# Layer 1 attention: gates by sigmoid, taps read from PSUM, the next step's front made inside the mixing

**Profiler page.** How to read it: one execution, slowest core, us unless ns; L and a number is a source line. 1 busy time by engine, 2 the same in 40 slices (tenths; PEclk the granted TensorE clock), 3 DMA queues, 4 the chain that set the end, 5 groups by cost and what they waited for, 6 DMA issues and landing times. The chain is left out here.

```text
span 781.3 us, 10144 instructions; the slowest of 8 cores (768.1 to 781.3 us)
## 1 busy us (share of the span) xinstructions
PE 631.2 (81%) x3724; PEld 551.5 (71%) x3724; DVE 460.0 (59%) x1014; ACT 379.5 (49%) x922; POOL 56.1 (7%) x42
## 2 busy tenths in 40 slices
PE   4689998999988975977986677967796766875997
PEld 3558997997976973856875566856695656864776
DVE  1484656646646232132197889898989898474331
ACT  1455674575484352132385557555755564343420
POOL 1100010001001002000000300030003000300000
PEclk9989999999999995889687998999899989879899
DMA  7730300300000001600259000030010001000400
GB/s 198 215 95 1 95 1 29 95 1 28 2 2 27 2 1 16 183 1 0 33 118 238 29 28 15 9 114 27 15 26 16 0 1 23 19 0 9 146 0 14
DMA packets 40381, 36.56 MB, mean 47 GB/s; under 512 B 15321, under 2 KB 30508, under 8 KB 40332
## 3 DMA queue, kind: packets, MB, share of 16 engines
q1 hardware_dynamic: 40332, 35.91, 16.9%
HBM read 35.65 MB, written 0.26 MB: 46 GB/s over the span
## 5 line engine op out<-in xcount | busy, mean ns | idle before, releaser
L2482 DVE SCALAR_TENSOR_TENSOR s_act_in<-s_pre,s_conv_all,s_act_in 128x256 f32<-128x256 f32 x144 | 78.0, 602 | 9.5 <-ACT s_act_in L2279 9.2
L1087 DVE SCALAR_TENSOR_TENSOR d_qkv<-d_pre,d_conv_all,d_qkv 128x256 f32<-128x256 f32 x144 | 61.9, 494 | 5.3 <-ACT d_qkv L948 4.9
L2123 PE MATMUL psum<-s_sq,s_lefts 128*128 128x128 f32 x224 | 40.3, 337 | 18.3 <-DVE s_sq L2590 13.2
L2123 PEld LDWEIGHTS psum<-s_sq,s_lefts 128*128 128x128 f32 x224 | 35.1, 230 | 23.9 <-issue 12.8
L2067 PE MATMUL psum<-s_pairs_level,s_uj 128*128 128x128 f32 x224 | 31.8, 282 | 23.9 <-DVE psum L2537 21.8
L720 PE MATMUL psum<-hT,h_w_in 128*128 128x256 f32 x192 | 46.6, 394 | 5.0 <-ACT d_v_tok L963 3.3
L780 PE MATMUL psum<-d_X,d_a_all 128*128 128x128 f32 x384 | 47.5, 277 | 2.9 <-ACT d_X L970 2.5
L1137 DVE COPY_PREDICATED d_X<-lower_pair_masks,psum 128x256 f32<-128x256 uint32 x40 | 19.8, 495 | 48.0 <-PE psum L810 48.0
L780 PEld LDWEIGHTS psum<-d_X,d_a_all 128*128 128x128 f32 x384 | 44.8, 192 | 4.2 <-issue 3.1
L2067 PEld LDWEIGHTS psum<-s_pairs_level,s_uj 128*128 128x128 f32 x224 | 27.5, 191 | 27.8 <-issue 15.9
L720 PEld LDWEIGHTS psum<-hT,h_w_in 128*128 128x128 f32 x192 | 36.6, 198 | 10.9 <-ACT d_v_tok L963 4.1
(11 more groups left out here) (370 smaller groups left out, 1457.3 us busy)
## 6 DMA issues: line engine op xcount, KB each, us to landing
ahead<-L_ffn_routed_w SPq DMA_DIRECT2D x2, 1408.0 KB, 15.3
h_w_in<-L_attn_wq SPq DMA_DIRECT2D x4, 512.0 KB, 6.7
h_w_in<-L_attn_wk SPq DMA_DIRECT2D x4, 512.0 KB, 7.7
h_w_in<-L_attn_wv SPq DMA_DIRECT2D x4, 512.0 KB, 8.6
h_w_o<-L_attn_wo SPq DMA_DIRECT2D x4, 512.0 KB, 4.0
h_w_in<-L_attn_Wk SPq DMA_DIRECT2D x4, 512.0 KB, 6.1
h_w_in<-L_attn_Ww SPq DMA_DIRECT2D x4, 512.0 KB, 7.2
h_w_in<-L_attn_Wq SPq DMA_DIRECT2D x4, 512.0 KB, 6.9
```

The lines of the kernel that those rows point to most:

```text
L1087: nc.vector.scalar_tensor_tensor(to, pre[:, w, h, tap:tap + T], conv_all[:, w, tap, m * HG + h:m * HG + h + 1], to, ALU.mult, ALU.add).the ...
L2123: last = nc.tensor.matmul(bank_of(r, l % 2), lefts[:, l, r, :], right_pair(aT[:, half * HG, :], r % 2 * P, BANK_KIND, l), start=True, stop ...
L2482: nc.vector.scalar_tensor_tensor(to, pre[:, p % 2, h, at:at + T], conv_all[:, min(w, V), m * HG + h, tap:tap + 1], to, ALU.mult, ALU.add). ...
```

**Old kernel.**

| what | before |
|---|---|
| time, median of 2 runs | 783.14 us (782.72 to 783.57) |
| the profiled execution | 783.32 us, span 781.3 us on core 3 (cores 768.1 to 781.3) |
| TensorE busy (matmul) | 631.2 us, 81% of the span |
| VectorE busy | 460.0 us, 59% |
| ScalarE busy | 379.5 us, 49% |
| GpSimd busy | 56.1 us, 7% |
| tap instructions of attention 1 on VectorE | 144, 78.0 us busy, mean 602 ns |
| left_end of the 4 steps starts (VectorE) | 430.6, then 509.00, then the last at 665.9 us |

**Task.**

```python
def short_conv(x, w):                       # 4 taps along the tokens
    xp = jnp.pad(x, ((0, 0), (K - 1, 0), (0, 0)))
    return jax.nn.silu(sum(xp[:, i:i + t] * w[:, i] for i in range(K)))
def step(carry, xs):
    Sk, Sv = carry
    q_t, k_t, v_t, w_t, g_t, b_t = xs
    gt = jnp.exp(g_t)
    bw = b_t[:, :, None] * w_t
    Sk = Sk * gt[:, :, None, :] + k_t[..., :, None] * bw[:, :, None, :]
    Sv = Sv * gt[..., None] + bw[..., None] * v_t[:, :, None, :]
    s = jnp.einsum('bhd,bhdm->bhm', q_t, Sk) * SCALE
    o_t = jnp.einsum('bhm,bhmd->bhd', jax.nn.softmax(s, axis=-1), Sv)
q, k, v, w = (short_conv(h @ W_, c_) for each; w uses cv)
w = l2norm(w);  g = log_sigmoid(h @ Wf1 @ Wf2);  beta = sigmoid(h @ Wb)
o = scan(step) ; gate = h @ Wg1 @ Wg2 + bg2
o = o * rsqrt(mean(o * o) + EPS) * norm_w * sigmoid(gate)
return o @ Wo
```

**Patch.**

- The taps read the projection in PSUM instead of a padded copy in SBUF (the copies, `take`, fall away; the taps become 1 to 3 tokens shorter). The order of the four projections is w, k, q, v instead of k, w, q, v.
- The decay gates are Sigmoid straight from PSUM instead of Abs, Exp, Ln, a VectorE step (`decays`) and Exp. The output gate is copied and then goes through Sigmoid instead of Exp, Ln, Exp.
- The sum of w's squares is made by ScalarE (Square) and TensorE (a column of ones) instead of a copy, a multiply and a reduction on VectorE.
- w, the pairs and V of step n + 1 are made inside the mixing of step n; the pairs are copied by ScalarE instead of VectorE.
- The left factors follow behind the mixing, between the pieces of the output's tail; one half of the output (`gate_output(1)`, `output(1)`) and the masks of the pairs move into the next levels.
- All taps but the last follow a level each: one in each of the six levels, none ahead of them.

```diff
-    ORDER = (K, W, Q, V)
-    IN_BANK = (6, 4, 6, 0)
+    ORDER = (W, K, Q, V)
+    IN_BANK = (2, 6, 2, 0)
+    FIRST_IN_BANK = (2, 6, 4, 0)
...
-                            decay_logits(n + 1)
-                        if ahead2 and l in (1, 3):
-                            project(0, n + 2, 6, (l // 2,))
+                        if ahead:
+                            if l == 0:
+                                decay_logits(n + 1)
+                            elif l == 3:
+                                turn_w(n + 1)
+                            elif l == NL - 2:
+                                multiply_pairs(n + 1)
+                                turn_v(n + 1)
...
+                def turn_w(m):
+                    pe.wait_ge(w_squared, m + 1)
+                    pe.wait_ge(conv_step, convolved(2, m))
+                    for i in range(U):
+                        h = i // HG * 2 + i % 2
+                        last = nc.tensor.matmul(c.psum[:, SUMS_BANK, i:i + 1], w_sq[:, h, place_of(h, i // 2 % 2)],
+                                                c.ones[:, 0:1], start=True, stop=True)
+                    last.then_inc(w_summed, 1)
+                    pe.wait_ge(gates_ready, 4 * m + 4)
+                    for i in range(U):
+                        last = nc.tensor.transpose(bank_of(i, 6), chunk(W, i), c.ident)
+                    last.then_inc(w_turned, 1)
+                def multiply_pairs(m):
+                    pe.wait_ge(silu_done, 4 * m + 3)
+                    pe.wait_ge(eps_added, m + 1)
+                    for i in range(U):
+                        last = nc.tensor.matmul(bank_of(i, 2), chunk(K, i), chunk(Q, i), start=True, stop=True)
+                    last.then_inc(pairs_done, 1)
+                def turn_v(m):
+                    pe.wait_ge(silu_done, 4 * m + 4)
+                    for i in range(U):
+                        last = nc.tensor.transpose(bank_of(i, 0), chunk(V, i), c.ident)
+                    last.then_inc(v_turned, 1)
...
-                            last = nc.tensor.transpose(view(c.psum[:, 6 + r // 2, :], r % 2 * 2 * P + i // HG, (2, P)),
-                                                       bw_tok[:, i, :], c.ident)
-                        last.then_inc(bw_turned, 1)
-                        if n is None:
-                            turn_k(m)
+                        turn_output(0, n)
+                    if ahead:
+                        pe.wait_ge(pairs_ready, m + 1)
+                        project(0, m + 1, (0,))
                     if n is not None:
-                        output(0)
-                        output(1)
+                        if m is not None:
+                            pe.wait_ge(bwT_ready, m + 1)
+                        turn_output(1, n)
+                    if ahead:
+                        project(0, m + 1, (1,))
+                    if n is not None:
+                        output(0, n)
+                    if m is None:
+                        output(1, n)
+                        return
+                    pe.wait_ge(k_ready, m + 1)
+                    if n is None:
+                        pe.wait_ge(zeros_set, 1)
+                    for half in range(2):
+                        nc.tensor.matmul(c.psum[:, half, :], zeros16[:, :],
+                                         zeros16[:, :].unsqueeze(1).broadcast_to([P, HG, P]), start=True, stop=True)
+                    turn_lefts(m, NL - 1)
...
-                def take(p, m, bank):
-                    if 4 * m + p >= 2:
-                        act.wait_ge(conv_step, convolved(p - 2, m))
-                    act.wait_ge(projected, 4 * m + p + 1)
-                    nc.scalar.activation(pre[:, p % 2, :, PAD:PAD + T], c.banks(bank, 2, T), ACT.Copy
...
                 def first_tap(p, m):
-                    w = ORDER[p]
-                    act.wait_ge(pre_ready, 4 * m + p + 1)
+                    w, bank = ORDER[p], in_bank(p, m)
+                    act.wait_ge(projected, 4 * m + p + 1)
                     for h in range(HG):
-                        last = nc.scalar.activation(conv_in(w)[:, h, :], pre[:, p % 2, h, PAD:PAD + T], ACT.Copy,
+                        last = nc.scalar.activation(act_in[:, w, h, :],
+                                                    c.psum[:, bank + h // 2, (h % 2) * T:(h % 2 + 1) * T], ACT.Copy,
                                                     scale=conv_all[:, min(w, V), m * HG + h, TAPS - 1:TAPS])
                     last.then_inc(first_tap_done, 1)
+                def square_w(m):
+                    act.wait_ge(silu_done, 4 * m + 1)
+                    nc.scalar.activation(w_sq, act_in[:, W, :, :], ACT.Square).then_inc(w_squared, 1)
+                def w_rnorm_of(m):
+                    act.wait_ge(eps_added, m + 1)
...
                 def gates(m):
-                    steps = g_temp[:, :, :].rearrange("p u n -> p (u n)").rearrange("p (h t) -> p h t", h=HG)
-                    act.wait_ge(g_ready, m + 1)
-                    nc.scalar.activation(firsts[:, 0:2, :, 0], steps[:, 0:2, 1:P + 1], ACT.Exp).then_inc(gates_ready, 1)
-                    nc.scalar.activation(firsts[:, 2:4, 0:P - 1, 0], steps[:, 0:2, P + 1:T], ACT.Exp).then_inc(gates_ready, 1)
...
-                def decay_logs(m):
+                    steps = c.banks(GATE_BANK, 2, T)
                     act.wait_ge(g_lin_done, m + 1)
-                    nc.scalar.activation(g_temp[:, :, :], c.banks(2, 2, P), ACT.Abs).then_inc(g_abs, 1)
-                    act.wait_ge(g_abs, 2 * m + 1)
-                    nc.scalar.activation(g_temp[:, :, :], g_temp[:, :, :], ACT.Exp, scale=-1.0).then_inc(g_abs, 1)
-                    act.wait_ge(g_abs, 2 * m + 2)
-                    nc.scalar.activation(g_temp[:, :, :], g_temp[:, :, :], ACT.Ln, bias=1.0).then_inc(g_log, 1)
+                    nc.scalar.activation(firsts[:, 0:2, :, 0], steps[:, 0:2, 1:P + 1], ACT.Sigmoid).then_inc(gates_ready, 1)
+                    nc.scalar.activation(firsts[:, 2:4, 0:P - 1, 0], steps[:, 0:2, P + 1:T], ACT.Sigmoid
+                                         ).then_inc(gates_ready, 1)
+                    nc.scalar.activation(firsts[:, 0:2, :, 1], steps[:, 2:4, P - 1:T - 1], ACT.Sigmoid
+                                         ).then_inc(gates_ready, 1)
+                    nc.scalar.activation(firsts[:, 2:4, 1:P, 1], steps[:, 2:4, 0:P - 1], ACT.Sigmoid
+                                         ).then_inc(gates_ready, 1)
                 def mixing(n, ahead):
-                    act.wait_ge(gate_exp, n + 1)
-                    nc.scalar.activation(gate[:, :, :], gate[:, :, :], ACT.Ln, bias=1.0).then_inc(gate_log, 1)
-                    act.wait_ge(gate_log, n + 1)
-                    nc.scalar.activation(gate[:, :, :], gate[:, :, :], ACT.Exp, scale=-1.0).then_inc(gate_ready, 1)
+                    act.wait_ge(gate_copied, n + 1)
+                    for h in range(HG):
+                        last = nc.scalar.activation(gate[:, h, :], gate[:, h, :], ACT.Sigmoid,
+                                                    bias=bias_all[:, n * HG + h:n * HG + h + 1])
+                    last.then_inc(gate_ready, 1)
                     if ahead:
-                        decay_logs(n + 1)
-                        silus(n + 1, 0, 3)
-                        if n + 2 < STEPS:
-                            take(0, n + 2, 6)
-                        silus(n + 1, 3, 4)
-                        nc.scalar.preload_act_table_set(EXP_LN)
+                        act.wait_ge(grown, 2 * (NL - 1) * n + 2)
+                        gates(n + 1)
+                        silus(n + 1, 0, 1)
+                        square_w(n + 1)
+                        silus(n + 1, 1, 4)
+                    nc.scalar.preload_act_table_set(EXP_LN)
+                    if ahead:
+                        w_rnorm_of(n + 1)
                     act.wait_ge(grown, 2 * (NL - 1) * (n + 1))
                     nc.scalar.activation(halves(a_start_T[:, 0, :], 0, BANK_KIND, NL - 1, 0, 2),
                                          halves(aT[:, HG, :], 0, BANK_KIND, NL - 1, 0, 2), ACT.Copy
                                          ).then_inc(a_start_copied, 1)
                     if ahead:
-                        gates(n + 1)
+                        take_pairs(n + 1)
+                        take_v(n + 1)
+                def take_v(m):
+                    act.wait_ge(v_turned, m + 1)
+                    nc.scalar.activation(v_tok[:, m % 2, :, :], c.banks(0, 2, P), ACT.Copy).then_inc(v_ready, 1)
+                def take_pairs(m):
+                    act.wait_ge(pairs_done, m + 1)
+                    nc.scalar.activation(pairs[:, :, :], c.banks(2, 2, P), ACT.Copy).then_inc(pairs_ready, 1)
...
                 def convolve(k, m):
-                    p, step = k // TAPS, k % TAPS
-                    w, tap = ORDER[p], TAPS - 1 - step
-                    if step == 1:
+                    p, shift = k // TAPS, k % TAPS
```

(129 more changed lines are left out.)

405 lines of the change are left out of this document (179 added, 226 removed).

**Estimate beforehand.** VectorE was taken to bound attention behind the mixing. Gains of 24 us there, 9 us in levels and softmax and 5 us in the first front sum to 38 us (745 us); less 3 us gives 748 us, range 732 to 768.

**Outcome.** Change in run time: -3.1%.

The changed kernel takes 758.4 us (median of 9 runs, 755.7 to 758.7) beside 781.8 us for the kernel before on the same chip; the ratio is 0.969 with a 95% interval of 0.968 to 0.971, so it is 3.1% or about 23 us faster. The profiled execution took 755.9 us with a span of 754.1 us on core 7 (cores 744.6 to 754.1).

What follows compares the result with a forecast made beforehand.

Steps and rivals of the forecast that it cites:

- The stretch behind the mixing: From where VectorE runs with few waits behind the mixing to TensorE's start on the left factors: 8 us less, three times.
- fills the place of the decay step: In the mixing on VectorE: the multiply of w, about 1.2 us, moves in where the decay step was.
- new waits in the new order: Behind the mixing: about 2 us of waits for TensorE and ScalarE vanish, but new ones come between left factors and tail.
- the other side's mechanism: TensorE's 4 us and ScalarE's Ln and Exp join the mixing's chain, taps no faster, left factors wait: about 785 us; slower 0.03.
- Taps from PSUM: In the levels: taps slowed while GpSimd masks (3.48 us for four, 1.66 once quiet) are spared part, 3 us per step.
- lost places: Two groups of taps lose their place ahead of the levels, which costs 1.5 us per step.
- Softmax: In softmax the output gate and the copy of V's projection no longer hold up ScalarE and TensorE: about 1.5 us.
- The first front: The first step's front, without w's squares and with early gates, gives another 5 us, once.
- an extra table load: A possible additional table load of ScalarE per step, for which 3 us are taken off the whole gain.

**Why the prediction was right, and where it was off.**

The prediction of 748 us (732 to 768) named the right direction and the right stretch; the kernel took 758.4 us, so the gain was 23 us where 35 were forecast. One step failed outright, several sizes were off, and that the time still came out in the range is partly luck. Per step the prediction counted 8 us gained behind the mixing, nothing lost in it, and 3 us gained in levels and softmax, 11 us. Measured were 10.2 us, 4.1 us lost, and 1.3 us, so 7.4 us: a gain that was set too small paid for half of a loss that was not seen.

In what follows left_end is the pair of VectorE instructions that ends the left factors, with which the levels of a step can begin; own_mix is the reduction at the start of the mixing; a step is the time from one left_end to the next, and there are three such distances.

The main cause of the gain is a shorter step: 78.4 us became 70.8 to 71.5 us, three times. Four parts of the change make it together; with all four undone the step was 78.2 to 78.8 us again. The largest of them is that the taps read PSUM. With a copy in SBUF put back for them the step was 75.3 us, 4.5 us longer, and the kernel took 768.2 us where the changed one would take 754 on that chip; with GpSimd's masks then cut to an eighth, the step was 71.8 us. So 3.5 of these 4.5 us are VectorE's taps being held up by GpSimd. Second comes w's norm on TensorE together with the work on w, pairs and V inside the mixing: 3.6 us per step when both are undone (TensorE's order there differed a little too), but 1.0 us when only the norm is put back on VectorE, and at most 0.9 us when only the place is undone. Third comes putting the left factors between the pieces of the output's tail: 2.6 us per step. These add to 10.7 us, more than the 7.6 us gained, so they overlap.

These are prices in the changed kernel. Against the kernel before, the gain shows elsewhere: from the first block product to left_end 12.0 us are saved, while left_end to own_mix, where the faster taps stand, takes 0.5 us more. With all four parts undone it took 36.7 us from left_end to own_mix, 4.3 us more than before the change, as taps, masks and half of the gated output had been moved there. So the taps from PSUM pay for the work that was moved in beside them.

- **The stretch behind the mixing falls from 23.5 to about 15 us.** The mechanism was right and its size too small: from the first block product to TensorE's turn of left_end it fell to 13.3 us, 10.2 us less where 8 were forecast. The prediction expected new waits in the new order; with the left factors put behind the tail VectorE waited 2.3 us there, and in the changed kernel 0.4 us, where the kernel before had 2.8 us.
- **The multiply of w "fills the place of the decay step" in the mixing, at no cost.** This is the step that failed. The mixing grew from 23.1 to 27.2 us, about 12 us over three steps. The sum put TensorE's part at nothing: its sums of w's squares (3.41 us) and w's turn (1.95 us) stand in the chain between two levels, at a granted clock of 0.50, and VectorE waits 4.30 us. All its waits in the mixing grew from 2.2 to 6.0 us, which is nearly the whole of the growth. The prediction had named this work only as the other side's mechanism, as "some 4 us"; it came true for the mixing, and not for the kernel. With w, pairs and V moved back behind the mixing the kernel took 749 to 752 us, no slower than the 754 us of the changed one on that chip: the mixing fell to 21.3 us and the stretch behind it rose to 16.3 to 17.9 us.
- **Taps from PSUM give 3 us per step, less 1.5 us for lost places.** The mechanism was right and both sizes were too small. Undone, they cost 4.5 us. The two groups that used to run ahead of the levels, beside TensorE's first products, now stand between levels at about 1.65 us each, 3.3 us. So about 1.2 us are left of the two terms, where 1.5 were forecast. From TensorE's first turn to own_mix the step gained 1.3 us (31.8 to 30.5 us), with half of the gated output and the masks now in it.
- **Softmax gives 1.5 us.** Not borne out as a gain of its own: levels and softmax together, from left_end on, went from 32.4 to 32.9 us, and what softmax alone gave was not parted from it.
- **The first front gives 5 us.** About right: from the first tap to left_end it took 41.5 us before and 37.1 us after on core 7, 41.6 and 35.1 us on core 3. It comes from what was not among the four parts: with these undone it still took only 36.1 to 36.7 us.
- **3 us for an extra table load.** The load is there, three of 1.28 us in a mixing instead of two. VectorE's long wait in that mixing was for TensorE, so no cost of the load shows; no run took it out.

One term stood in no sum, the last step, in which no taps are left to be made faster. On core 7 three steps and the first front gave 23.0 + 4.4 = 27.4 us, and its end of attention came 23.3 us earlier: its first tap was 0.4 us later, and its last step was 3.7 us longer than before (57.7 us against 54.0 from left_end to the next block's statistics). The clock alone doesn't explain it: the granted clock was 0.85 there and 0.86 in the kernel before. Core 3 took 54.1 us at 0.92, no less than before at the lower clock. Why the last step grew is open; the masks and half of the gated output were moved into it too.

Four taps from SBUF beside a mask of GpSimd took 2.28 to 3.61 us, four from PSUM beside the same mask 1.65 us, and four from SBUF with the mask cut to 0.32 us took 1.66 to 1.73 us. The Trainium skill, SBUF — State Buffer, section "Who interferes with whom", says that a VectorE instruction with two inputs in SBUF contends with a GpSimd instruction that reads SBUF, while one with at most one such input, outside the modes that use both of VectorE's ports, does not. This case's traces agree.

What stays open: the Sigmoid gates, the pairs copied by ScalarE and the masks moved into the levels were not parted from each other; together they give nothing per step beside the four parts, and with the rest of what stays they shorten the first front. How much of the mixing's growth is the clock was not tried: TensorE's sums and w's turn took 3.41 and 1.95 us at a granted clock of 0.50 inside the mixing, and 1.84 and 1.07 us at 1.00 when they stood behind it.

**What to carry to other kernels.**

Look at which of VectorE's operands lie in SBUF while GpSimd works: an input left in PSUM can be worth more than the copy that it saves (3.5 of 4.5 us per step here). Work moved from a full stretch into a "free" one joins the chain of that stretch on every engine that it touches, so price it on the engine that the others wait for there. And undo parts in pairs as well as singly: two parts that cost 1.0 us or less when undone alone cost 3.6 us per step together.

**What was not expected of the hardware.**

- The same 16 matmuls of 128x128 by one column took 3.41 us inside the mixing, at a granted clock of 0.50 (1.2 GHz), and 1.84 us behind it. Ahead of those at 0.50 TensorE had paused twice for 2.22 us; in the window before the pauses the granted clock was 1.00. With w's work moved back behind the mixing TensorE's clock in the mixing also fell to 0.50 (459 to 467 us on core 3), and was at 1.00 again when the 16 came.
- The three masks that VectorE makes now begin while GpSimd makes the own pairs (493.61 us, 2.36 us), and take 3.68 us where they took 1.89 us before. No cost of it shows here, as VectorE waits 2.88 us for TensorE behind them.
